# Attention stage: later first loads, evenly spread maxima tiles, row shifts split on GpSimd with a lead of 22

## The diff under test

The first loads of groups 1, 2 and 3 are issued at steps 0, 16 and 56 and no longer ahead of all steps, and the rows of ones are waited for by group. The maxima tiles of a chunk are put in another order, in which diagonal and full tiles alternate evenly. VectorE makes only the negated maximum; GpSimd, after the mask of the same step, makes the high and the low part. The transposes come two steps after the last maxima (`M_LAG`) and no longer one, and the lead is 22 steps.

```diff
--- before.py
+++ after.py
@@ -474,15 +474,30 @@
     NU = len(UNITS)
     NBG = B * NKV
     STEPS = NBG * NU
-    MAXES = [(c, h, t, j) for c in range(CPB) for t in range(TPC) for j in range(c + 1) for h in (1, 0, 3, 2)]
+
+    def chunk_maxes(c, rg):
+
+        heads = [h for h in range(GS) if h % NRG == rg]
+        full = [(c, h, t, j) for t in range(TPC) for h in heads for j in range(c)]
+        diag = [(c, h, t, c) for t in (3, 0, 2, 1) for h in heads]
+        if rg == 0:
+            diag = diag[len(diag) // 2:] + diag[:len(diag) // 2]
+        n = len(full) + len(diag)
+        at = {(2 * i + 1) * n // (2 * len(diag)) for i in range(len(diag))}
+        full, diag = iter(full), iter(diag)
+        return [next(diag) if k in at else next(full) for k in range(n)]
+
+    MAXES = [x for c in range(CPB) for pair in zip(chunk_maxes(c, 1), chunk_maxes(c, 0)) for x in pair]
     NM = len(MAXES)
     MPS = NM // NU
     NBANK = 7
-    LEAD = 20
+    LEAD = 22
+    M_LAG = 2
     AV_LAG = 2
     C_LAG = 4
     ROWS = GS * TPC
     NPR = 4
+    FIRST_LOADS = {0: 1, 16: 2, 56: 3}
     first = [u for u in range(NU) if u == 0 or UNITS[u - 1][0] != UNITS[u][0]]
     final = [u for u in range(NU) if u == NU - 1 or UNITS[u + 1][0] != UNITS[u][0]]
     on_diag = [u for u, (c, kb) in enumerate(UNITS) if kb >= TPC * c]
@@ -508,7 +523,7 @@
     def program(s):
 
         xs = [("x", k) for k in maxes_of(s)]
-        ev = [("m",) + e for e in m_events(s - 1)] + [("c",) + e for e in c_events(s, C_LAG)]
+        ev = [("m",) + e for e in m_events(s - M_LAG)] + [("c",) + e for e in c_events(s, C_LAG)]
         if not 0 <= s < STEPS:
             st = [None] * GS
         else:
@@ -545,9 +560,11 @@
         zeroed = [sem(f"zeroed{g}") for g in range(NKV)]
         m_rows = [sem(f"m_rows{c}") for c in range(CPB)]
         c_out = [sem(f"c_out{c}") for c in range(CPB)]
-        (ones_set, sT_ready, exp_done, mask_done, pv_done, mb_ready, mb_used, m_step, nm_ready,
+        ones_set = [sem(f"ones_set{g}") for g in range(NKV)]
+        nm_max = sem("nm_max")
+        (sT_ready, exp_done, mask_done, pv_done, mb_ready, mb_used, m_step, nm_ready,
          cT_ready, rz_ready) = (
-            sem(n) for n in ("ones_set", "sT_ready", "exp_done", "mask_done", "pv_done", "mb_ready",
+            sem(n) for n in ("sT_ready", "exp_done", "mask_done", "pv_done", "mb_ready",
                              "mb_used", "m_step", "nm_ready", "cT_ready", "rz_ready"))
         NLD = NRG * (len(Q_PART) + len(K_PART)) + 1
 
@@ -575,15 +592,18 @@
                     sp.dma_start(v[:, g].rearrange("p (c t) w -> p c (t w)", c=CPB),
                                  scr["v_in"][b, :, g]).then_inc(loaded[g], 16)
 
-                for g in range(NKV):
+                def load_first(g):
                     load(0, g)
                     for rg in range(NRG):
                         for hl in range(2):
                             row = RG * rg + KR + hl
                             sp.dma_start(ks[row:row + 1, g, :].bitcast(F32),
-                                         w["ones"][0:S // 64, :].bitcast(F32)).then_inc(ones_set, 16)
-
+                                         w["ones"][0:S // 64, :].bitcast(F32)).then_inc(ones_set[g], 16)
+
+                load_first(0)
                 for s in ALL_STEPS:
+                    if s in FIRST_LOADS:
+                        load_first(FIRST_LOADS[s])
                     for e in program(s):
                         if e[0] == "m":
                             _, bg, c = e
@@ -612,14 +632,26 @@
                         r = slice(RG * rg + 32, RG * (rg + 1))
                         nc.gpsimd.memset(qs[r, g].bitcast(F32), 0.0).then_inc(zeroed[g], 1)
                         nc.gpsimd.memset(ks[r, g].bitcast(F32), 0.0).then_inc(zeroed[g], 1)
-                for n in range(STEPS):
-                    if n % NU in on_diag:
-                        bg, c, kb, off = unit(n)
-                        wait_apart(pool, exp_done, GS * n + GS, passed)
-                        blk = pr[:, n % NPR, :, off:off + P]
+                for g in range(1, NKV):
+                    pool.wait_ge(zeroed[g], 2 * NRG)
+                for s in ALL_STEPS:
+                    if 0 <= s < STEPS and s % NU in on_diag:
+                        bg, c, kb, off = unit(s)
+                        wait_apart(pool, exp_done, GS * s + GS, passed)
+                        blk = pr[:, s % NPR, :, off:off + P]
                         nc.gpsimd.affine_select(out=blk, in_=blk, compare_op=ALU.is_ge, fill=0.0, base=0,
                                                 pattern=[[0, GS], [1, P]],
                                                 channel_multiplier=-1).then_inc(mask_done, 1)
+                    for bg, c in m_events(s):
+                        m = bg * CPB + c
+                        if m >= 1:
+                            pool.wait_ge(mb_ready, turn["m", (m - 1) // CPB, (m - 1) % CPB] + 1)
+                        pool.wait_ge(nm_max, m + 1)
+                        by_group = nm[:].rearrange("p (r x) -> p r x", r=NRG)
+                        nc.gpsimd.tensor_copy(nml[:, :, 0, :], by_group).then_inc(m_step, 1)
+                        pool.wait_ge(m_step, m + 1)
+                        nc.gpsimd.tensor_tensor(nml[:, :, 1, :], by_group, nml[:, :, 0, :].bitcast(F32),
+                                                ALU.subtract).then_inc(nm_ready, 1)
 
             @block.scalar
             def _(act):
@@ -688,14 +720,10 @@
                     for bg, c in m_events(s):
                         m = bg * CPB + c
                         dve.wait_ge(mb_used, turn["x", maxes_of(s)[-1]] + 1)
+                        if m >= 1:
+                            dve.wait_ge(nm_ready, m)
                         nc.vector.tensor_reduce(nm[:], mx[:, c % 2, :, 0:c + 1], AX.X, ALU.max,
-                                                negate=True).then_inc(m_step, 1)
-                        dve.wait_ge(m_step, 2 * m + 1)
-                        by_group = nm[:].rearrange("p (r x) -> p r x", r=NRG)
-                        nc.vector.tensor_copy(nml[:, :, 0, :], by_group).then_inc(m_step, 1)
-                        dve.wait_ge(m_step, 2 * m + 2)
-                        nc.vector.tensor_tensor(nml[:, :, 1, :], by_group, nml[:, :, 0, :].bitcast(F32),
-                                                ALU.subtract).then_inc(nm_ready, 1)
+                                                negate=True).then_inc(nm_max, 1)
 
             @block.tensor
             def _(pe):
@@ -706,8 +734,8 @@
                             bg, c, kb, off = unit(n)
                             g, rg, hf = bg % NKV, h % NRG, h // NRG
                             if h == 0 and n % NU in first:
-                                if n < NBG:
-                                    pe.wait_ge(ones_set, 16 * 2 * NRG * NKV)
+                                if bg < NKV and c == 0:
+                                    pe.wait_ge(ones_set[g], 16 * 2 * NRG)
                                 pe.wait_ge(m_rows[c], 16 * NRG * (bg + 1))
                             wait_bank(pe, e)
                             r = slice(RG * rg, RG * (rg + 1))
```

## The computation

```python
xn = layernorm(x)                      # x: (4, 2048, 256)
q = (xn @ wq.T).reshape(b, s, 4, 4, 16)   # 4 groups of 4 heads, 16 wide
k = (xn @ wk.T).reshape(b, s, 4, 16)
v = (xn @ wv.T).reshape(b, s, 4, 16)
att = einsum('bsgmd,btgd->bgmst', q, k) / 4
att = softmax(where(causal, -inf, att))
ctx = einsum('bgmst,btgd->bsgmd', att, v).reshape(b, s, 256) @ wo.T
x = x + ctx + experts(layernorm_ffn(xn))
```

## The kernel as it stood

| what | value |
|---|---|
| time, median of 3 runs | 3020.6 us (3019.86 to 3024.7) |
| profiled execution | 3016.38 us, span 3014.6 us |
| TensorE busy | 2666.1 us (88%) |
| VectorE busy | 2082.6 us (69%) |
| ScalarE busy | 1615.0 us (54%) |
| GpSimd busy | 413.7 us (14%) |
| maxima of full tiles (line 660), VectorE | 1536 of 681 ns |
| maxima of diagonal tiles (line 666), VectorE | 1024 of 488 ns on the mean |

### Profiler output for the unedited kernel

The page is one execution under the profiler, slowest core; times in us unless marked ns, Lnnn a source line. Parts: engine busy times, 40 slices in busy tenths (PEclk is TensorE's granted clock), DMA queues, the critical chain, the costliest instruction groups (busy, mean ns, idle before and its releaser), DMA issues. The chain is left out here.

```text
span 3014.6 us, 48833 instructions
## 1 busy us (share of the span) xinstructions
PE 2666.1 (88%) x16291; PEld 1591.6 (53%) x16291; DVE 2082.6 (69%) x5148; ACT 1615.0 (54%) x3282; POOL 413.7 (14%) x458
## 2 busy tenths in 40 slices
PE   4854999999999999999999999977697978979999
PEld 2432444444444444444444444356585867869999
DVE  6865888888888889988888988551525431226665
ACT  2530767767776777776677777762534541112221
POOL 1231110010011001100100110124031330011000
PEclk9985999999998999998999999998898988989999
DMA  4999031133033123303321000041422316756654
GB/s 132 321 269 116 7 41 22 25 42 42 5 44 40 21 28 42 42 10 38 42 27 21 7 7 5 9 163 56 146 70 111 125 49 196 216 176 196 195 194 145
DMA packets 191591, 259.50 MB, mean 86 GB/s; under 512 B 66820, under 2 KB 138632, under 8 KB 189864
## 3 DMA queue, kind: packets, MB, share of 16 engines
q1 hardware_dynamic: 170632, 237.17, 31.9%
q10 hardware_dynamic: 20768, 19.93, 2.1%
HBM read 155.16 MB, written 100.70 MB: 85 GB/s over the span
## 5 line engine op out<-in xcount | busy, mean ns | idle before, releaser
L633 ACT ACTIVATE att_pr<-att_ring 128x512 f32<-128x512 f32 (+3 forms) x2560 | 1176.8, 546 | 543.5 <-PE att_ring L714 537.2
L660 DVE TENSOR_REDUCE att_mx<-att_ring 128x1 f32<-128x512 f32 x1536 | 947.7, 681 | 103.6 <-PE att_ring L727 101.5
L727 PE MATMUL att_ring<-att_ks,att_qs 48*128 48x512 f32 (+3 forms) x2560 | 902.5, 443 | 56.3 <-DMA att_v<-v_rows 35.2
L714 PE MATMUL att_ring<-att_qs,att_ks 64*128 64x512 f32 (+3 forms) x2560 | 794.0, 417 | 30.2 <-DMA att_ks<-w_ones 26.3
L714 PEld LDWEIGHTS att_ring<-att_qs,att_ks 64*128 64x128 f32 x2560 | 420.8, 193 | 580.5 <-DVE att_mx L660 277.6
L753 PE MATMUL att_acc<-att_pr,att_v 128*32 128x512 f32 (+3 forms) x5120 | 624.5, 561 | 2.2 <-ACT att_cT L640 1.5
L727 PEld LDWEIGHTS att_ring<-att_ks,att_qs 48*128 48x128 f32 x2560 | 429.9, 195 | 236.0 <-ACT att_pr L633 147.6
L666 DVE CUSTOM_DVE_ANT_0 att_junk<-att_ring,w_causal 128x128 bf16<-128x128 f32 (+3 forms) x1024 | 458.5, 488 | 110.0 <-PE att_ring L727 74.7
L620 POOL TENSOR_SCALAR_AFFINE_SELECT att_pr<-att_pr 128x512 f32<-128x512 f32 x256 | 162.4, 634 | 1565.1 <-ACT att_pr L633 1565.1
L1173 ACT CAST com_e1h<-com_tp 128x1024 fp32r<-128x1024 f32 x64 | 64.5, 1014 | 262.8 <-PE com_tp L1246 236.6
L970 PE MATMUL dis_lp<-dis_y,dis_lg 128*128 128x257 f32 x512 | 119.5, 398 | 83.9 <-ACT dis_lg L857 83.9
(11 more groups left out here) (140 smaller groups left out, 2933.9 us busy)
## 6 DMA issues: line engine op xcount, KB each, us to landing
slot_exps<-dis_e SPq DMA_DIRECT2D x64, 512.0 KB, 2.6
com_e<-slot_exps SPq DMA_DIRECT2D x64, 512.0 KB, 3.5
att_qs<-q_parts SPq DMA_DIRECT2D x96, 256.0 KB, 12.1
q_parts<-proj_part SPq DMA_DIRECT2D x32, 512.0 KB, 3.8
att_ks<-k_parts SPq DMA_DIRECT2D x96, 128.0 KB, 12.8
y_rows<-proj_y SPq DMA_DIRECT2D x16, 512.0 KB, 4.3
y_cols<-proj_yT SPq DMA_DIRECT2D x16, 512.0 KB, 5.1
context<-att_cn SPq DMA_DIRECT2D x64, 128.0 KB, 2.2
```

The costliest lines, as they stand in the source:

```text
L633: nc.scalar.activation(pr[:, s % NPR, h, off:CH], ring[:, bank_of["s", s, h], off:CH], ACT.Exp, scale=float(HD) ** -0.5).then_inc(exp_done, 1)
L660: nc.vector.tensor_reduce(dst, ring[:, bank, :], AX.X, ALU.max).then_inc(mb_used, 1)
L714: nc.tensor.matmul(ring[:, bank_of[e], off:CH], ks[r, g, kb * P:(kb + 1) * P], qs[r, g, c, hf * CH + off:(hf + 1) * CH], start=True, stop= ...
L727: nc.tensor.matmul(ring[:, bank_of[e], 0:wd], qs[r, g, c, q0:q0 + P], ks[r, g, j * CH:j * CH + wd], start=True, stop=True).then_inc(mb_rea ...
```

## Timing with the edit

The kernel now needs 3.2% less time.

The changed kernel takes 2925.25 us (median of 4 runs, 2923.14 to 2929.25) against 3022.65 us of the kernel before on the same chip: a ratio of 0.9678, 95% interval 0.966 to 0.9695, 97 us less. Times are medians of all runs; the ratios leave out the one run (of the lead alone, 3053 us) in which the chip was in a slower state. The prediction was 2952 us with a range of 2918 to 2986 us.

The account below looks back on a forecast made before the run. The prediction took TensorE and VectorE to limit each other in the attention stage, each waiting somewhere in every step. Front 22, transposes 31, maxima and splits 20, less 5 for late loads: 68 us saved, thus 2952 us, range 2918 to 2986 us.

Parts of the forecast that it names:

- The wait at the transposes: Steady state: TensorE waits 31.5 us for VectorE's split and 14.7 us more; one more step saves two thirds, 31 us.
- The maxima were spread: Attention steps: with mixed tiles VectorE keeps pace more often beside narrow scores; 20 us together with the splits leaving VectorE.
- The time that leaves VectorE: 64 splits of two 0.17 us instructions leave VectorE, 22 us of its time; within the 20 us shared with spread maxima.
- The front: Before the first score: the 26.3 us wait for rows of ones goes; 26.3 - 5.0 + 1 = 22 us saved.
- the price: Loads of groups 1 to 3 run beside the scores, with shift rows queued behind them: 5 us lost.
- Lead 22: Two added steps holding only maxima, 2.48 us each, counted against the front; perhaps 1 us back at the end.
- The way to the other side: Mixed order lengthens each of 640 steps by 0.15 us, 96 us, giving about 3060 us; chance of slower 0.05.
- The 57 us: The prediction's rough figure for the other savings, set against 96 us of longer steps to give about 3060 us.

## Review

### Why the prediction was right in direction, and too small

The main cause of the 97 us is one kind of wait: TensorE stood at the four transposes of a pair (one of 16 pairs of batch and group, of 40 steps each) for shifts that VectorE had not finished, 49.4 us in all between 300 and 1960 us, and behind one of these waits, 0.87 us at step 4, the granted clock fell to its lower level in most pairs. In the changed kernel the idle time before the transposes is 0.0 us. With only the transposes put one step later the kernel before took 2966.8 us for 3026.7 us; with only the new order of the maxima 2966.5 us; with both 2944.1 us for 3023.3 us, 79 of the 97 us (60 to 87 us by the interval of the ratio).

- **The wait at the transposes was found and sized wrongly.** The prediction took two thirds of 46 us of waiting, 31 us; the extra step alone took 60 us off the kernel. Nearly the whole wait was path: with the whole change a pair at full clock went from 102.35 to 99.5 us, and 49.4 us of waits over 16 pairs are 3.1 us in each. And a term is missing, the clock. Two pairs that kept full clock took 102.3 and 102.4 us, the first 15 pairs together 1578 us, which is 43 us above 15 times 102.35 us: nearly as much as the waits themselves. The page before showed it, with the granted clock below full in many slices of the attention, and the windows too, with 0.94 to 0.99. The prediction read the waits and not this column.
- **The maxima were spread for another reason than the one given.** The prediction held that VectorE would keep pace better, and counted 20 us for this and for the time that GpSimd takes over. The order alone took 60 us off, and 19 us beside the later transposes. What it does first of all is to bring the last maxima of a chunk sooner, so that VectorE is less behind when the shift is due: the idle time before the transposes fell from 49.4 to 17.1 us by the order alone. It did not mend the wait at step 4, which stayed at 0.85 us; that the low clock behind it still became rarer and shorter is not explained by any run.
- **The time that leaves VectorE was worth nothing that shows.** 22 us of instructions went to GpSimd; with the split put back on VectorE the changed kernel took 2928.0 us (ratio 0.9697, against 0.9678 of the whole change), and pairs the same 99.5 us. Once the transposes come later and tiles are mixed, VectorE's 92 us of a pair don't set its length.
- **The front came as forecast, the price did not.** The first score started 19.9 us earlier (22 forecast). But the loads of later groups beside the scores were counted at 5 us, and the first two pairs took 109.1 and 108.8 us where later ones take 99.5 us. With all loads ahead of the steps again they took 106.3 and 100.5 us, the first score came 21.7 us later, and the ratio was 0.9679 against 0.9678. What was earned at the front was given back in the next 200 us, nearly or wholly.
- **Lead 22 was counted as a cost.** Alone it changed nothing (ratio 1.0007, 0.9973 to 1.0042): the wait went along to the new steps, and the low clock with it. With later transposes and the new order there, lead and late loads together brought 16 us more; some 12 us of these lie in steady pairs and so are left for the lead. That part is worked out from two kernels, and not from a run of its own.
- **The way to the other side did not come.** Mixed tiles were feared to lengthen every step by 0.15 us; with the order alone, pairs took 100.3 us where the clock stayed up, for 102.4 us before. (The 57 us set against these 96 us is no sum of the terms, which give 48 us without the spread.)
- **In part it was luck.** Front, lead and the price of the loads were put at 17 us together, and lead and late loads did bring 16 us, but mostly in the steady pairs and not at the front. The waits and the maxima were put at 51 us, where the later transposes and the new order brought 79 us; this is most of the 29 us by which the sum was too small.

That the low clock comes with these waits is shown from two sides. Where the transposes were moved by the lead alone, it moved from step 4 to step 22. Where the transposes came one step later and the wait before them was gone, all pairs after the first stayed at 0.98 to 1.00, where pairs of the kernel before had 0.92 to 1.00. In the kernel before, the four microseconds from the wait at step 4 on had a clock of 0.58, the next four 0.50. Which wait brings it is open: a wait of 1.05 us at step 20 never did, and the few short falls that were left with the later transposes came at step 25, with no wait before a transpose. The Trainium skill, TensorE: Matmul & The Clock Gate, section "A second HAM failure mode: psum-queue depth-cycling", tells of a kernel that goes round its PSUM banks and whose short idle times between groups of matmuls make the clock swing between its two levels. The trace agrees: this kernel goes round seven banks, and the clock fell at a wait of 0.87 us, though not at each such wait.

Most of what the late loads cost comes from the shift rows of chunk 3, which are issued behind them. In the changed kernel VectorE has these rows at 340.4 us, their DMA is issued, and TensorE waits until 346.30 us, when the load has ended; the clock falls during this wait and stays low for some 8 us behind it. The same comes in the next pair: two waits, 10.8 us in all, and neither is there with all loads ahead of the steps (TensorE's timeline and sum of waits, then windows with the granted clock and the busy share of the DMA engines as third and second number from the end):

```profile
340.04 1.07 PE L781 MATMUL att_acc<-att_pr,att_v 128*32 128x512 f32 x8
346.30 0.79 PE L742 MATMUL att_ring<-att_qs,att_ks 64*128 64x512 f32 x1 [5.19 <-DMA att_qs<-att_mrow]
```

```profile
PE att_ring L742 <- DMA att_qs<-att_mrow: 10.8, 2, 5.6
```

```profile
340.00:346.30 6.30, 1.11 (x11) 0.16 (x9) 1.58 (x6) 0.94 (x2) 0.00 (x0) 0.82 0.78 94
346.30:355.00 8.70, 8.70 (x44) 4.78 (x48) 5.14 (x15) 5.98 (x12) 0.00 (x0) 0.54 0.00 0
```

The Trainium skill, DMA: Bandwidth & Descriptors, section "Queues, rings and completion order", says that the DMAs which one sequencer issues share one row of rings, and that each ring is consumed in order. The trace agrees: both come from SyncE, and the small rows landed when the DMA engines fell idle.

### What to carry to other kernels

Where a producer on another engine has its result ready just after an in-order engine asks for it, two means help: ask one step later, or let the producer finish its last pieces sooner; either alone took 60 us off here, and they overlap (79 us). Read the granted clock in windows around each repeated wait: here the low clock behind one wait of 0.87 us, and not behind a longer one, cost nearly as much as all waits together. And before loads are moved out of a start-up wait, look at what small, urgent transfers will be issued behind them.

### What the runs showed of the hardware that was not expected

- One wait of 0.87 us was followed by more than 4 us at half clock; in a pair where this happened the same matmuls took 105.8 us, in one where it did not 102.4 us. A wait of 1.05 us at another step of the same pairs was never followed by it.
- GpSimd's two small instructions take 0.20 and 0.22 us by the profile, whose spans on GpSimd are rough, against 0.17 us on VectorE (minimum, median and maximum in ns, in the changed kernel):

```profile
L651 POOL CAST att_nml<-att_nm x64: 196/196/198, 243.4 to 1839.4; 128x16 fp32r<-128x16 f32 x64
L653 POOL TENSOR_TENSOR att_nml<-att_nm,att_nml x64: 218/221/225, 243.7 to 1839.7; 128x16 fp32r<-128x16 f32 x64
```
